# Maxima in two batches, convolution in the last units, and one row tile's convolution moved from TensorE to VectorE

**Trace summary.** The page is one execution under the profiler, slowest core; times in us unless marked ns, Lnnn a source line. Parts: engine busy times, 40 slices in busy tenths (PEclk is TensorE's granted clock), DMA queues, the critical chain, the costliest instruction groups (busy, mean ns, idle before and its releaser), DMA issues.

```text
span 189.6 us, 2688 instructions; the slowest of 8 cores (187.3 to 189.6 us)
## 1 busy us (share of the span) xinstructions
PE 147.8 (78%) x986; PEld 107.3 (57%) x986; DVE 112.0 (59%) x190; ACT 77.5 (41%) x150; POOL 89.7 (47%) x79
## 2 busy tenths in 40 slices
PE   0899995979959866997499709917999999985740
PEld 0478974967647435764376405715777777753620
DVE  6965567334673584038755987885075448755860
ACT  3545171335951352344337252825635354620110
POOL 5370028307580740198035832567448529858230
PEclk9999997599999995589757985985699999999785
DMA  4564999100060000000000000000001100002302
GB/s 82 159 175 105 234 290 307 45 0 0 0 166 6 2 0 0 3 0 0 0 0 3 2 0 0 0 5 0 0 0 55 59 0 0 5 0 111 114 36 85
DMA packets 3571, 9.71 MB, mean 51 GB/s; under 512 B 480, under 2 KB 480, under 8 KB 3552
## 3 DMA queue, kind: packets, MB, share of 16 engines
q1 hardware_dynamic: 2272, 5.25, 10.0%
q0 software_dynamic: 1280, 4.23, 7.4%
HBM read 7.38 MB, written 2.10 MB: 50 GB/s over the span
## 4 chain that ended last, share of the span: by engine, by line
PE 54%; DVE 24%; issue 7%; DMA 7%; ACT 3%; POOL 2%; POOLq 0%; DVEq 0%
PE pair L1265 12%; PE bank L1276 8%; PE pair L1299 8%; PE pair L1313 7%; DVE bank L1600 7%; DVE neg_max_short L1581 6%; PE pair L1237 5%; DMA weights_then_rows<-woT 4%; DVE weights_then_rows L1635 4%; PE pair L1225 3%; PE bank L1215 2%; DMA xg<-x_rows,token_at 2%; PE pair L1215 2%; PE bank L1286 2%; DVE bank L1603 2%
## 5 line engine op out<-in xcount | busy, mean ns | idle before, releaser
L1749 POOL TENSOR_TENSOR prob_sum_short<-prob_sum_short,prob_short 128x768 f32<-128x768 f32 (+1 forms) x24 | 35.1, 1462 | 39.0 <-ACT prob_short L1424 37.6
L1581 DVE TENSOR_REDUCE neg_max_short<-pair 128x2 f32<-128x576 f32 x40 | 29.9, 755 | 27.5 <-PE pair L1237 27.5
L1424 ACT ACTIVATE prob_short<-pair,tail 128x768 f32<-128x768 f32 (+1 forms) x40 | 28.7, 737 | 33.0 <-PE pair L1265 33.0
L1237 PE MATMUL pair<-q_parts_short 64*128 64x288 f32 x80 | 16.7, 429 | 18.7 <-DVE neg_max_short L1581 17.4
L1265 PE MATMUL pair<-q_parts_short 64*128 64x384 f32 (+1 forms) x240 | 29.4, 360 | 0.0
L1635 DVE SCALAR_TENSOR_TENSOR weights_then_rows<-xg,weights_then_rows 128x512 f32<-128x512 f32 x28 | 28.7, 1041 | 0.4
L1276 PE MATMUL bank<-prob_short,v_short 128*64 128x384 f32 (+1 forms) x160 | 27.1, 455 | 0.0
L1237 PEld LDWEIGHTS pair<-q_parts_short 64*128 64x128 f32 x80 | 8.7, 218 | 31.8 <-DVE neg_max_short L1581 22.4
L1265 PEld LDWEIGHTS pair<-q_parts_short 64*128 64x128 f32 x240 | 23.4, 232 | 2.5 <-issue 1.9
L1749 POOL TENSOR_TENSOR prob_sum_short<-prob_short 128x768 f32<-128x768 f32 (+1 forms) x8 | 11.8, 1474 | 12.7 <-ACT prob_short L1424 12.7
L1600 DVE RECIPROCAL bank<-bank 128x384 f32<-128x384 f32 (+1 forms) x8 | 15.7, 1958 | 2.5 <-PE bank L1286 2.5
(11 more groups left out here) (129 smaller groups left out, 247.7 us busy)
## 6 DMA issues: line engine op xcount, KB each, us to landing
x_by_channel<-x SPq DMA_DIRECT2D x2, 1024.0 KB, 12.9
weights_then_rows<-wqT SPq DMA_DIRECT2D x1, 1024.0 KB
weights_then_rows<-woT SPq DMA_DIRECT2D x1, 1024.0 KB, 8.2
wo_by_row<-wo SPq DMA_DIRECT2D x1, 1024.0 KB, 16.5
xg<-x_rows,token_at POOLq DMA_INDIRECT x8, 3.8
out<-weights_then_rows,token_at POOLq DMA_INDIRECT x8
mask<-maskT SPq DMA_DIRECT2D x1, 4.0 KB, 1.9
```

The lines of the kernel that those rows point to most:

```text
L1237: last = nc.tensor.matmul(s[:, hh, 0:HALF], high[:, i * P:(i + 1) * P], high[:, a * HALF:(a + 1) * HALF], start=True, stop=True)
L1424: taken(nc.scalar.activation(r.prob[:, step % PROBS, :, 0:nq], s[:, :, 0:nq], ACT.Exp, bias=m.tail[:, i:i + 1], scale=SCALE), ("S", u, i))
L1581: taken(nc.vector.tensor_reduce(r.neg_max[:, u % 2, a, :, i - tiles_of(u)[0]], s[:, :, 0:HALF], AX.X, ALU.max, negate=True), ("M", u, i, a))
L1749: nc.gpsimd.tensor_tensor(total, first, r.prob[:, step % PROBS, :, 0:nq], ALU.add).then_inc(m.summed, 1)
```

**Old kernel.**

| | before |
|---|---|
| median of 3 runs | 193.17 us |
| profiled execution: time, span of its slowest core | 191.68 us, 189.6 us |
| TensorE (matmul) busy | 147.8 us, 78% |
| VectorE busy | 112.0 us, 59% |
| ScalarE busy | 77.5 us, 41% |
| GpSimd busy | 89.7 us, 47% |
| chain that ended last | TensorE 54%, VectorE 24%, DMA 7%, issue 7% |
| granted TensorE clock, cores | 0.859 to 0.883 |

**Task.**

```python
def reference(x, cond, Wq, Wo):          # x (8, 512, 1024), cond (8, 1024) of 0 and 1
    # attention with 8 heads of 64; queries, keys and values are one projection
    q = transpose(x, (0, 2, 1)) @ Wq.T
    qh = q.reshape(B, T, 8, 64).transpose(0, 2, 1, 3)
    scores = einsum('bhqd,bhkd->bhqk', qh, qh) / 8
    logits = (scores * cmask + (1 - cmask) * -1e30) * rmask   # masks of cond: keys, queries
    ctx = einsum('bhqk,bhkd->bhqd', softmax(logits), qh)
    x = x + transpose(ctx.transpose(0, 2, 1, 3).reshape(B, T, 512) @ Wo.T, (0, 2, 1))
    # causal convolution along the 512 channels, 8 taps, one filter for each of the 1024 tokens
    return x + depthwise_conv(x, cond[:, None, :])   # taps: rows of cond over the batch
```

**Patch.** The maxima of a unit stand in its first two batches, three or two in each. VectorE normalises at the end of the second batch and splits the context one unit later, behind the first maximum. VectorE's convolution steps begin with unit 5, in the order of tiles 5 and 6, 0 and 1, then 3; tile 0 is among them, and TensorE convolves tiles 2 and 4. The output weights are loaded behind the rows of `x`, and their high and low parts are made chunk by chunk in units 0 to 3. The mean's product with the query weights is four plain matmuls in place of twelve of split operands. The stores of tiles 5, 6, 0 and 1 come later.

```diff
-PIECES = (1, 1, 1), (1, 0, 1), (1, 0)
+PIECES = 4 * (((1, 1, 1), (1, 1, 1), (0, 0)),) + 2 * (((1, 0, 1), (1, 0, 1), (0, 0)),) + \
+    2 * (((0, 0, 0), (0, 0, 0), (0, 0)),)
-TENSOR_TILES, POOL_TILES, LAST_TENSOR = (0, 2, 4), (7,), 4
-SPREAD_AT = PAIRS - 1, PAIRS, PAIRS + 1
+TENSOR_TILES, POOL_TILES, LAST_TENSOR = (2, 4), (7,), 4
+SPREAD_AT = PAIRS, PAIRS + 1
-CONV_STEPS = [(j, tap) for tap in TAP_ORDER for j in (5, 6)] + [(j, tap) for j in (1, 3) for tap in TAP_ORDER]
-CONV_BY = (0, 0, 0), (0, 0, 0), (0, 0, 2), (3, 5, 7), (9, 11, 12), (13, 15, 16), (18, 20, 22), (24, 24, 24)
+CONV_STEPS = [(j, tap) for two in ((5, 6), (0, 1)) for tap in TAP_ORDER for j in two] + [(3, tap) for tap in TAP_ORDER]
+CONV_BY = 5 * ((0, 0, 0),) + ((3, 6, 9), (12, 16, 19), (23, 28, 32))
-EXTRAS_BY = 0, 2, 2, 4, 8, 10, 13, 15
+EXTRAS_BY = 0, 0, 0, 2, 5, 8, 12, 15
-MADE_BY = (0, 0, 0), (0, 0, 0), (0, 0, 0), (0, 1, 2), (3, 4, 5), (5, 6, 7), (8, 9, 10), (11, 12, 12)
-STORES = (), (), (), (), (), (5, 6), (), (0, 1), (7, 2, 4, 3)
+MADE_BY = (0, 0, 0), (0, 0, 0), (0, 0, 0), (0, 0, 1), (2, 3, 3), (4, 5, 5), (6, 8, 9), (10, 11, 12)
+STORES = (), (), (), (), (), (), (), (5, 6), (0, 1, 7, 2, 4, 3)
...
     sp.wait_ge(m.rows_in[SHORT // P], 16)
-    sp.dma_start(m.wo_t[:], m.woT.rearrange("(c p) n -> p c n", p=P)).then_inc(m.wo_in, 16)
     for n in range(2):
...
+    sp.dma_start(m.wo_t[:], m.woT.rearrange("(c p) n -> p c n", p=P)).then_inc(m.wo_in, 16)
     sp.dma_start(m.wo_by_row[:], m.wo.rearrange("(c p) n -> p c n", p=P)).then_inc(m.wo_rows_in, 16)
...
-                (1, 0): [(("V", 1, 0), 4), (("V", 1, 1), 5), (("MEAN",), N_BANK)],
-                (2, 0): [(("V", 2, 0), 4), (("V", 2, 1), 5), (("MB",), N_BANK)],
-                (3, 0): [(("V", 3, 0), 4), (("V", 3, 1), 5)],
+                (1, 0): [(("MEAN",), N_BANK), (("V", 1, 0), 4), (("V", 1, 1), 5)],
+                (2, 0): [(("V", 2, 0), N_BANK), (("V", 2, 1), 4), (("MB",), 5)],
+                (3, 0): [(("V", 3, 0), N_BANK), (("V", 3, 1), 4)],
-                (5, 2): [(("W", 1), 5), (("A", 0), None)],
+                (5, 2): [(("W", 1), 5)],
-                (6, 1): [(("C", 0), 5), (("A", 2), None)],
+                (6, 1): [(("A", 2), None)],
...
-        pe.wait_ge(m.xbar_high, 1)
-        pe.wait_ge(m.xbar_low, 1)
+        pe.wait_ge(m.channel_mean, DC)
         for c in range(DC):
-            for n, (mean, wq) in enumerate(((r.xbar_hi, m.wq_hi), (r.xbar_lo, m.wq_hi), (r.xbar_hi, m.wq_lo))):
-                last = nc.tensor.matmul(s, mean[:, c:c + 1].to_broadcast([P, P]), wq[:, c, :],
-                                        start=c == 0 and n == 0, stop=c == DC - 1 and n == 2)
+            last = nc.tensor.matmul(s, r.xbar[:, c:c + 1].to_broadcast([P, P]), m.wq_t[:, c, :],
+                                    start=c == 0, stop=c == DC - 1)
...
-        if key == ("Q", 1, 0):
-            act.wait_ge(m.wo_in, 16)
-            nc.scalar.activation(m.wo_hi[:], m.wo_t[:], ACT.Copy).then_inc(m.wo_high, 1)
...
+            if u < DC and b == 2:
+                high_of_wo(u)
...
-            for key in order.maxima(u, b):
+            for n, key in enumerate(order.maxima(u, b)):
                 work(key)
+                if n == 0 and b == 0 and 1 < u <= PAIRS + 1:
+                    low_of_context(u - 2)
             for v in order.closing(u, b):
                 combine(v)
-            if b == 2 and u:
-                normalise(u - 1)
...
-            if b == 2 and u:
+            if b == 2 and u > PAIRS:
                 low_of_context(u - 1)
             conv_to(CONV_BY[u][b])
+            if b == 1 and u:
+                normalise(u - 1)
```

More of the change, by code:

```diff
@@ L1091, in __init__ @@
                 self.pieces[u, b] = []
-                for spot, count in enumerate(PIECES[b]):
+                for spot, count in enumerate(PIECES[u][b]):
                     self.pieces[u, b].append(pieces[:count])
@@ L1159, in short_memory @@
         r.xbar = sb("xbar", [P, DC])
-        r.xbar_hi, r.xbar_lo = sb("xbar_hi", [P, DC], F32R), sb("xbar_lo", [P, DC], F32R)
         r.attended_mean = sb("attended_mean", [P, DC])
@@ L1292, in output_rows @@
             claim(("W", j))
-            pe.wait_ge(m.wo_high, 1)
-            pe.wait_ge(m.wo_low, 1)
+            pe.wait_ge(m.wo_high, DC)
+            pe.wait_ge(m.wo_low, DC)
         pe.wait_ge(m.ctx_low, PAIRS if j < 3 else PAIRS + pairs[-1] + 1)
@@ L1443, in channel_means, with high_of_wo @@
                                  accum_out=r.xbar[:, c:c + 1]).then_inc(m.channel_mean, 1)
-    def high_of_means():
-        act.wait_ge(m.channel_mean, DC)
-        nc.scalar.activation(r.xbar_hi[:], r.xbar[:], ACT.Copy).then_inc(m.xbar_high, 1)
+    def high_of_wo(c):
+        act.wait_ge(m.wo_in, 16)
+        nc.scalar.activation(m.wo_hi[:, c, :], m.wo_t[:, c, :], ACT.Copy).then_inc(m.wo_high, 1)
     def mean_row():
@@ L1525, in short_scalar @@
                 high_of_context(u - 1)
[L1526 to L1529, removed]
+            if u == 0 and b < 2:
+                channel_means(b)
+            if u < DC and b == 2:
+                high_of_wo(u)
             products_to(MADE_BY[u][b])
@@ L1562, in low_of_projection @@
         taken(nc.vector.tensor_tensor(low, s[:, 0:HALF], f32(high), ALU.subtract), ("Q", p, a))
-    def low_of_mean():
-        dve.wait_ge(m.xbar_high, 1)
-        nc.vector.tensor_tensor(r.xbar_lo[:], r.xbar[:], f32(r.xbar_hi[:]), ALU.subtract).then_inc(m.xbar_low, 1)
     def mean_through_wo(chunks):
@@ L1631, in conv_step @@
             dve.wait_ge(m.taken["MB"], 1)
+            dve.wait_ge(m.wo_low, DC)
             ins = nc.vector.tensor_scalar(y, x, m.last_tap[:, j:j + 1], None, ALU.mult)
@@ L1665, in short_vector @@
         for b, steps in enumerate(BATCHES):
-            for key in order.maxima(u, b):
+            for n, key in enumerate(order.maxima(u, b)):
                 work(key)
+                if n == 0 and b == 0 and 1 < u <= PAIRS + 1:
+                    low_of_context(u - 2)
             for v in order.closing(u, b):
                 combine(v)
-            if b == 2 and u:
-                normalise(u - 1)
-            if (u, b) == (1, 0):
-                low_of_mean()
             if u == 1 and b < 2:
@@ L1712, in store, with low_of_wo_chunk @@
         scatter(j)
+    def low_of_wo_chunk(c):
+        pool.wait_ge(m.wo_high, c + 1)
+        nc.gpsimd.tensor_tensor(m.wo_lo[:, c, :], m.wo_t[:, c, :], f32(m.wo_hi[:, c, :]),
+                                ALU.subtract).then_inc(m.wo_low, 1)
     def extra(n):
@@ L1732, in extra @@
         ins.then_inc(m.extra_added, 1)
-    low_of_wo(nc, pool, m)
     done = 0
@@ L1752, in short_gpsimd @@
             gather(nc, pool, m, len(GROUPS) - 1)
+        if u < DC:
+            low_of_wo_chunk(u)
         for n in range(done, EXTRAS_BY[u]):
@@ L1817, in cond_attn_conv @@
         m.mean_projected, m.mean_taken = sem("mean_projected"), sem("mean_taken")
-        m.mean_high, m.xbar_high, m.xbar_low = sem("mean_high"), sem("xbar_high"), sem("xbar_low")
+        m.mean_high = sem("mean_high")
         m.extra_made, m.extra_added, m.last_products = sem("extra_made"), sem("extra_added"), sem("last_products")
```

**Estimate beforehand.** VectorE's in-order queue was taken to hold TensorE up in units 1 to 4, and VectorE to bound the late units after the change. Terms 16 + 2.5 - 9 gave 9.5 to 12 us off, taken as 11.5: 181.5 us, range 172 to 190.

**After the run.** The kernel now needs 6.0% less time.

The changed kernel takes 181.52 us (median of four runs, 181.23 to 181.79), where the kernel before took 193.0 us beside it: a ratio of 0.940 (95% interval 0.937 to 0.944).

What follows compares the result with a forecast made beforehand.

Steps and rivals of the forecast that it cites:

- The gain of units 1 to 4, forecast 16 us: About 52 to 130 us: convolution and normalisation leave VectorE's path that holds TensorE up, 16 us gained.
- the 62 us: Units 1 to 4 after the change, in place of 78 us; about 15 us of TensorE a unit, unit 4 some 9.
- scores of 1.28 us each: Units 1 to 4: five scores at 1.28 us each within a unit's about 15 us of TensorE.
- The 2 to 3 us for the load of the output weights: Ahead of the second projection: ScalarE no longer waits for the weights, 2 to 3 us of an 8.17 us chain piece.
- The late units, forecast 9 us longer: Units 5 to 7: VectorE gets 32 convolution steps instead of 12 and bounds them, 9 us given back.
- the forecast 46 us: Units 5 to 7: 33 us of steps plus about 13 us of other VectorE work, where they took 37 us.
- the 3.92 us of the first tile's convolution: Late in the kernel: the first tile's convolution on TensorE, 3.92 us in the chain, goes.
- The tail, forecast unchanged at 18 us: From normalisation to the last store: stays at about 18 us.
- the uncontended 0.76 us: VectorE's convolution steps: some run at 0.76 us instead of 1.04 us, the reason for taking 11.5 us off.

**Why the prediction came out right, and where its terms did not.**

**The main cause.** The kernel became 11.5 us faster because, in units 1 to 4, VectorE empties the products for the maxima without the normalisation's and the split's waits between them, and TensorE hardly pauses there. With the old order of maxima, normalisation and split put back and everything else of the change kept, the kernel took 192.0 us: 10.5 of the 11.5 us were gone. That was the core of the forecast: VectorE's in-order queue holds TensorE up, and normalisation and convolution steps stand on the path. The measured time, 181.52 us, met the forecast of 181.5 us, but by terms that missed in both directions.

**The gain of units 1 to 4, forecast 16 us, was 22.2 us** (73.8 to 51.6 us). The forecast put these units at 62 us in place of 78: three units of 15 us and one of 9 us of TensorE's products make 54 us, and 8 us are left for what comes on top. The stretches measure 51.6 and 73.8 us, so the forecast had 10.4 us too much after the change and 4.2 us too much before it. Both terms of the 62 us were too large. The products were priced with scores of 1.28 us each, which is their time at the half clock; at the full clock the same eight products take 0.71 us. Both stand in the chain of the kernel before (granted clock 0.50 and 1.00 there):

```profile
32.69 1.28 PE pair L1265 x8
...
47.61 0.71 PE pair L1265 x8
```

For the fifteen scores of units 1 to 3 that is an estimated 8.6 us; some products that the forecast did not list make up for part of it, and TensorE was busy for 48.5 us. Of the 8 us on top, 3.1 us came: TensorE's idle time fell from 16.6 us (73.77 less 57.22) to 3.1 us (51.57 less 48.49). The forecast named the low clock of the old stretch, but its price for the scores kept that clock after the change. The granted clock rose from 0.79 to 1.00, and nearly the same products took 8.7 us less (57.22 to 48.49; about 1 us of this is the mean's product, 4.57 us in the chain before and 3.63 us after). That the shorter waits brought the clock back is argued from what the runs have in common: the clock of most cores fell where waits were put back, and with products without use put into TensorE's waits near the end it rose in the tail from 0.66 to 0.83. So a shorter wait paid twice, in idle time and in clock. It does not follow from the length of a wait alone: with the maxima and the normalisation alone put back, two cores of one die waited for the same reduction for 1.07 us, one then fell to the half clock, and its units 1 to 4 took 58.6 us, the other's 54.0. The Trainium skill's page "TensorE: Matmul & The Clock Gate", under "Loop structure matters more than you think", says that copying results out on VectorE leaves the clock alone when the next products follow immediately, and that a long wait for a DMA between products does not. The changed kernel's trace agrees with the first (1.00 with TensorE idle for 3.1 of 51.6 us); no run here shows a long wait for a DMA in these units.

**The late convolution pays little by itself.** The forecast named the convolution steps and the normalisation together as what came off the path, and did not weigh them against each other. With the steps of tiles 5 and 6 put back into units 2 to 4, these units took 61.4 us instead of 51.6, so the steps were on the path, but the late units became 6.6 us shorter, and the kernel took 184.3 us. Net the late convolution is worth 2.8 us, the order 10.5 us.

**The 2 to 3 us for the load of the output weights were not there.** The first scores of unit 1 began at 51.10 us and at 50.93 us before. The 8.17 us in the chain before was how long the transfer lay on the chain back from ScalarE's wait, but that wait itself was short: TensorE finished the projection at 26.34 us, and ScalarE, held up by the weights, took it at 27.23 us. So 0.9 us could be had at most. In the profiled execution after, the last gathered rows came later by as much (a 5.20 us piece of the chain for 4.29 us), which hides what little there was.

**The late units, forecast 9 us longer, were 9.5 us longer** (46.7 to 56.2 us), for the reason given: VectorE is busy for 46.93 us against the forecast 46 us, in steps of 1.09 us (over the whole kernel) against 1.04 us. But the forecast took 46 us for the whole stretch, in place of 37: each was some 10 us less than the stretch measures, and the two errors cancel in the difference. What comes on top of VectorE's work after the change is mainly a wait of 5.4 us for the first output product. The forecast listed the 3.92 us of the first tile's convolution as removed from TensorE. That was worth nothing, as VectorE's queue bounds these units: with tile 0 put back on TensorE the late units took 50.5 us and the kernel 176.9 us. The move of the first tile costs 4.6 us.

**The tail, forecast unchanged at 18 us, was 21.3 us.** This term was missed. In the late units VectorE has more to do than TensorE, so TensorE waits (5.6 us before its last denominators), the granted clock in the tail is 0.66, where it was 0.92 before, and the last 16 convolution products take 6.7 us where they took 4.0 us. With 38 products without use put into these waits, those 16 took 4.0 us, the tail 19.6 us and the kernel 179.7 us. The rest of the tail's growth is in the same place: the wait ahead of the last output products was not wholly filled (2.0 us remained), and they still ran at the half clock (2.9 us for six of them, 1.7 us before the change).

So the sum of the terms, 16 + 2.5 - 9 = 9.5 us, and the measured one, 22.2 - 0.2 - 9.5 - 3.0 = 9.5 us by the profiled spans, agree because two errors of about 6 us cancel. The forecast then took 11.5 us, since some steps would run at the uncontended 0.76 us. At least half did (the median is 0.752 us), but their mean, 1.09 us, stayed above the 1.04 us counted, and 2 of the 11.5 us between the medians do not show in the spans. The range and the direction were sound; the exact hit was luck. What stays open is how the parts add up: order, late convolution and tile 0 make 10.5 + 2.8 - 4.6 = 8.7 us of the 11.5. In units 1 to 4 the order (13.6 us) and the late convolution (9.8 us), each taken back alone, add up to 23.4 us for the 22.2 us gained; how much of it comes back in the late units depends on the other parts. The loads and the mean's product in four plain products were not taken apart.

**What to carry to other kernels.**

When two engines hand one buffer to and fro, count what stands on the in-order queue between two hand-overs, not how busy the engine is: here VectorE was equally busy in the good and the bad order (33.5 and 33.1 us in units 1 to 4), and 10.5 us lay in where the maxima, the normalisation and the split stood. Work moved off such a path must go where its engine has room; moved into a stretch that this engine then bounds, it comes back, and the engine that now waits loses clock as well. Price a shortened wait on TensorE with the products behind it at the full clock.

**What the runs showed of the hardware.**

A convolution step of VectorE has no one price. In the changed kernel, the steps by line, then three windows of the same kernel (engines in the order TensorE, its weight loads, VectorE, ScalarE, GpSimd), and VectorE's steps in the first and the last of them:

```profile
L1627 DVE SCALAR_TENSOR_TENSOR weights_then_rows<-xg,weights_then_rows x35: 737/752/1781, 108.0 to 172.0; 128x512 f32<-128x512 f32 x35
```

```profile
131.50:137.70 6.20, 5.01 (x36) 3.92 (x32) 6.20 (x5) 1.24 (x3) 5.90 (x5) 1.00 0.00 0
141.00:152.70 11.70, 8.66 (x60) 6.35 (x60) 11.70 (x12) 3.92 (x8) 8.62 (x7) 0.82 0.01 2
167.20:172.80 5.60, 5.60 (x15) 4.19 (x13) 5.32 (x8) 0.00 (x0) 0.00 (x0) 0.55 0.02 6
```

```profile
131.50 6.32 DVE L1627 SCALAR_TENSOR_TENSOR weights_then_rows<-xg,weights_then_rows 128x512 f32<-128x512 f32 x4
...
167.29 5.48 DVE L1627 SCALAR_TENSOR_TENSOR weights_then_rows<-xg,weights_then_rows 128x512 f32<-128x512 f32 x7
```

With GpSimd busy for 5.90 of 6.20 us, four steps took 6.32 us (1.58 each); with 8.62 of 11.70 us, ten took 11.74 us (1.17 each); with GpSimd idle, seven took 5.48 us (0.78 each). The median is 0.752 us and the longest 1.781 us. The Trainium skill's "GPSIMD Engine Reference", under "Key points", says that GpSimd shares its SBUF interfaces with VectorE and contends with instructions of two SBUF inputs; these steps are such, and the trace agrees. The mean of 1.04 us before the change served as a price for the steps after it, 1.09 us, while GpSimd was busy for 62% of the late units before and 64% after.

The half clock did not come on all cores alike. In the changed kernel all eight cores kept 1.00 through units 1 to 4. With the maxima and the normalisation put back, after the same wait of 1.07 us one core of a die kept the full clock and another fell to the half, and 4.5 us in units 1 to 4 hung on that.
